# A vision tower in fp32: first attention on four row tiles, reordered T5 layers, regrouped last experts

## The chip, the cores and the metric

The kernel runs on the 8 cores of one Trainium2 chip. Every core runs the same program on its own two of sixteen images and needs nothing of the others. The metric is the device time of the slowest core, in microseconds. PE is TensorE, DVE VectorE, ACT ScalarE, POOL GpSimd, and SP issues the DMAs.

## What is computed

All of it is fp32. An image gives 64 patches, a class token makes 65 tokens of 192 features, and the core's two images make 130 columns.

```python
h = patch_embedding_with_two_layer_norms(x); h = concat([cls_tok, h])      # 65 tokens
h = h + taylor_attention(layer_norm(h))       # 12 heads of 16
h = h + t5_stack(layer_norm(h))               # 4 layers, 12 heads of 64, FFN 768
h = h + attention_with_196_shared_tokens(layer_norm(h))   # 12 heads of 16
h = h + relu2_experts(layer_norm(h))          # shared + 8 experts, sigmoid router, 2 chosen

# taylor_attention: phi(x) = [1, x/2, (x outer x)/(4*sqrt(2))]
A = einsum(q', k')                            # q', k' = phi(q), phi(k)
A_total = A * causal + A
y = (A_total @ v) / sum over keys of A_total  # the reference sums in features
out = y @ Wo
# t5_stack, layer i: RMS norms, h += softmax(q k^T + bias) v @ attn_o
#   y = relu(nx @ wi) @ wo; in layers 1 and 3 also
#   y += sum of the 2 best of 8 experts, softmax weight * (gelu(nx @ w1[e]) @ w2[e])
#   h += y
# relu2_experts: shared(x) + sum of 2 chosen of weight_e * square(relu(x @ w1[e])) @ w2[e]
```

## The kernel before

The features stand on the partitions, as a chunk of 128 (chunk 0) and one of 64 (chunk 1), and the 130 tokens on the free axis; `T` is 130, `N` is 65, `IMAGES` 2, `HEADS` 12, `HG` 4 heads in one of `NG` = 3 groups, `HP` = 32 rows to a head of 16. Every engine has its program written out by hand, one block per engine, and they meet in semaphores: an instruction signals with `then_inc`, another engine waits with `wait_ge`, or with `wait(engine, counter, layer, n)` for counters that go on from layer to layer. So the order of the work is the order of the code. `mm` (L1194) records every matmul, whose profile line is therefore L1195 everywhere. An fp32 matmul shows as two records in a trace; an order counts it once.

**Weights.** SP issues the DMAs in the order of `LOADS` (L73) into a ring of slots, and `PARTS` (L83) says how many issues one entry takes. An entry is waited for with `loaded(engine, name)` (L508). `a_o` is the output projection of the first attention.

**First attention.** PE writes k and q into banks 1 and 0 and the values into bank 2 (`keys_and_queries`, `values`, L1332 to L1335). DVE takes the rstd in and makes `k3` and `q3`. Then a block layout is made: for each group of four heads, `qz` holds on the 32 rows of head x the queries in columns x of the four blocks and zeros elsewhere; ACT copies one of the four (L671), DVE three (L920). A score matmul takes all 128 rows of `k3` and `qz` and gives four heads at once, 65 x 260, so there are six for three groups and two images, each with its own ACT square of 1 + qk/4 (L684) and its own DVE pass, which adds 1 and multiplies with the causal mask that doubles (L929). The values have an added column of ones, so each head's matmul of 17 columns gives contexts and their sum, with tokens on the partitions. DVE takes the reciprocals and multiplies (L933, L934), PE transposes into banks 3 and 4 (L1356, L1357), ACT and DVE copy these (L687, L937), `back` projects with four matmuls of `a_o` and DVE adds to the residual `hT` (L940). `keep_warm(n, bank)` (L1250) is n matmuls of no use on `mean_of`, which fill PE's waits; `ln_mean(1)` starts the next norm.

**T5 layer.** After the norm PE makes q and k (12 heads of 64, two to a chunk of 128 rows), and the values in four units, one for a half of the heads and an image; a value unit is a first-chunk matmul `values0(h, i)` and two half-row ones in `values1(i)`. `scores(layer, h)` (L1417) makes the 24 score matmuls of one half of the heads and both images in two parts of six, in which the row tiles of 64 alternate; the second part waits for the first one's completion (`s_part`). Per unit, DVE adds the bias (L972) and takes the maximum (L979), POOL subtracts it (L570), ACT takes the exponential (L710). ACT also writes the values with their scale from bank to `v` (L724). PE transposes a unit (`transposed`, L1394, L1398), DVE copies it (L1017), PE makes sums and contexts (`contexts`, L1401), ACT the reciprocals (L614, L616), DVE the product (L1022), then the output projection. The FFN follows with `project0` (first chunk) and `project1_both` (second chunk on two row tiles), `squares` being the moments of the next norm.

**Layers 1 and 3.** After the dense FFN's hidden part PE waits for `xn` (`g_xn`, two chunks from DVE L883), makes the gate's logits and goes on to the experts, two at a time (`two_up`, `two_down`).

**Last experts.** Eight experts lie in four pairs. Pair p has three columns groups of 130 in bank p + 1: expert 2p, expert 2p + 1, and the second chunks of both. First come the first-chunk matmuls of all pairs, then sixteen small ones with 64 rows (`TILES`), whose order alternates row tiles and banks, with waits in `r_tile`. ACT takes relu and square per pair (L828, L830), for which it waits for all sixteen. DVE makes the router's weights, `cwT` (L1181), and the product of the shared expert with the rstd (L1179). PE spreads the weights over the partitions with `sel` into `SPREAD_BANKS`, DVE multiplies per pair (L1185), PE projects down.

## Time and profile before

| | |
|---|---|
| median of 3 runs | 291.91 us (288.97 to 292.59) |
| the profiled execution | 291.36 us, span of its slowest core (core 4) 289.2 |
| spans of the cores 0 to 7 | 286.7, 286.3, 288.7, 289.1, 289.2, 286.0, 286.6, 287.2 |
| PE busy | 268.7 us, 93% of the span, 2710 records |
| weight loads of PE (beside its matmuls) | 230.7 us, 80% |
| DVE busy | 107.4 us, 37% |
| ACT busy | 107.3 us, 37% |
| POOL busy | 63.2 us, 22% |
| moved by DMA | 42.00 MB, 145 GB/s in the mean |

A busy time is the sum over an engine's instructions; the engines run beside each other, so these do not add up. The ends of matmuls are modelled, and a group of them ends some 0.2 us after its last one was issued. The table says which engine is nearly always busy; what an edit moves is to be read from the stretch in which it stands.

### The profile page before, as it was taken

How to read it: one execution, taken by the hardware profiler on the slowest of the kernel's cores; microseconds unless marked ns; L12 is line 12 of the kernel's file. 1: busy time of each engine (PE TensorE's matmuls, PEld its weight loads, DVE VectorE, ACT ScalarE, POOL GpSimd, SP SyncE). 2: the span in 40 equal slices, each digit the busy share in tenths (PEclk: the TensorE clock that was granted, in tenths of full speed). 3: DMA queues.
4: the chain of work that ended last, by engine and by line, in shares of the span. 5: the costliest groups of instructions: out<-in, count | busy, mean ns of one | idle time of the engine just before them, and what ended most of it. 6: DMA issues, size and time to landing. Idle time of an engine off the chain costs nothing.

```text
span 289.1 us, 7360 instructions; the slowest of 8 cores (286.0 to 289.2 us)
## 1 busy us (share of the span) xinstructions
PE 268.7 (93%) x2710; PEld 230.7 (80%) x2710; DVE 107.4 (37%) x294; ACT 107.3 (37%) x295; POOL 63.2 (22%) x82
## 2 busy tenths in 40 slices
PE   7999989998998999998999899999998979999895
PEld 7888975896688999987589668899997746788774
DVE  2436337334635312213733462530221465442431
ACT  2234136331733312402633173331241548871440
POOL 7200114110310322210411130032352024520000
PEclk9999999999999999999999999999999999999968
DMA  6999999996325699895419633348500000000000
GB/s 151 289 270 235 303 278 302 301 295 224 126 85 165 149 210 248 234 298 174 169 35 299 224 102 65 101 94 196 160 2 0 3 1 2 0 0 2 3 1 14
DMA packets 29138, 42.00 MB, mean 145 GB/s; under 512 B 13520, under 2 KB 21392, under 8 KB 29104
## 3 DMA queue, kind: packets, MB, share of 16 engines
q1 hardware_dynamic: 28960, 41.34, 49.7%
q8 instruction: 22, 0.36, 0.5%
q10 hardware_dynamic: 144, 0.20, 0.2%
q14 instruction: 12, 0.10, 0.1%
HBM read 41.43 MB, written 0.10 MB: 144 GB/s over the span
## 4 chain that ended last, share of the span: by engine, by line
PE 85%; issue 4%; DVE 3%; ACT 2%; DMA 2%; SPq 0%; DVEq 0%; ACTq 0%
PE bank L1195 81%; DMA ring<-in_weights 2%; PE bank L1398 2%; PE bank L1648 1%; DVE big L1017 1%; ACT big L795 1%; ACT qT L719 1%; DVE mx L1121 0%; DVE kz L1109 0%; DVE xn L883 0%; ACT rstd L614 0%; DVE ug L965 0%; DVE mx L1125 0%; ACT rstd L616 0%; DVE big L1185 0%
## 5 line engine op out<-in xcount | busy, mean ns | idle before, releaser
L1195 PE MATMUL bank<-big,ring 128*128 128x130 f32 (+1 forms) x640 | 67.9, 287 | 1.5 <-ACT big L828 0.8
L1195 PEld LDWEIGHTS bank<-big,ring 128*128 128x128 f32 (+1 forms) x640 | 61.7, 176 | 6.4 <-issue 4.4
L1195 PE MATMUL bank<-xn,ring 128*128 128x130 f32 (+1 forms) x384 | 35.2, 278 | 0.0
L1195 PEld LDWEIGHTS bank<-xn,ring 128*128 128x128 f32 (+1 forms) x384 | 33.4, 189 | 1.0
L589 POOL TENSOR_TENSOR big<-big 128x390 f32<-128x390 f32 x16 | 17.6, 1117 | 62.9 <-ACT big L768 31.5
L1195 PE MATMUL bank<-ug,ring 128*128 128x130 f32 (+1 forms) x288 | 28.7, 282 | 0.7 <-DVE ug L965 0.6
L1195 PEld LDWEIGHTS bank<-ug,ring 128*128 128x128 f32 (+1 forms) x288 | 25.7, 189 | 2.8 <-issue 1.8
L1075 DVE TENSOR_TENSOR big<-big 128x390 f32<-128x390 f32 x16 | 12.1, 769 | 42.2 <-ACT big L768 35.4
L768 ACT ACTIVATE big<-bank 128x390 f32<-128x390 f32 x32 | 13.7, 501 | 36.3 <-PE bank L1195 36.3
L1195 PE MATMUL bank<-mean_of 128*128 128x128 f32 x118 | 18.7, 311 | 1.6 <-DVE mean_half L845 1.6
L570 POOL TENSOR_TENSOR big<-big,mx 65x390 f32<-65x390 f32 x16 | 13.4, 835 | 29.8 <-DVE mx L979 29.8
L551 POOL TENSOR_SCALAR ug_next<-uT,vec 128x130 f32<-128x130 f32 x14 | 8.4, 616 | 49.4 <-DVE ug L965 43.9
L1195 PE MATMUL bank<-big,v 128*64 128x65 f32 (+2 forms) x264 | 19.1, 237 | 0.1
L1195 PEld LDWEIGHTS bank<-mean_of 128*128 128x128 f32 x118 | 16.9, 222 | 2.2 <-issue 2.1
L1195 PE MATMUL bank<-ring,ug 128*65 128x384 f32 (+1 forms) x64 | 17.8, 497 | 0.0
L1195 PEld LDWEIGHTS bank<-big,v 128*64 128x64 f32 (+2 forms) x264 | 16.3, 136 | 1.6 <-issue 0.4
L603 POOL TENSOR_TENSOR big<-big,sm 65x522 f32<-65x522 f32 x11 | 11.6, 1054 | 23.6 <-DVE sm L1132 23.6
L694 ACT ACTIVATE sq<-uT 128x130 f32<-128x130 f32 x16 | 4.8, 311 | 28.9 <-DVE uT L955 28.5
L710 ACT ACTIVATE big<-big 65x390 f32<-65x390 f32 x16 | 8.4, 523 | 18.7 <-POOL big L570 18.7
L1195 PEld LDWEIGHTS bank<-kz,qT 64*65 64x65 f32 (+1 forms) x204 | 8.5, 135 | 7.8 <-issue 7.0
L1195 PE MATMUL bank<-kz,qT 64*65 64x65 f32 (+1 forms) x204 | 11.1, 233 | 3.4 <-ACT qT L719 1.7
L1195 PE MATMUL bank<-big,kz 128*65 128x261 f32 x48 | 12.6, 392 | 1.4 <-ACT big L795 0.9
(193 smaller groups left out, 358.4 us busy)
## 6 DMA issues: line engine op xcount, KB each, us to landing
ring<-in_weights SPq DMA_DIRECT2D x51, 576.0 KB, 6.8
ring<-in_weights SPq DMA_DIRECT2D x19, 384.0 KB, 6.3
ring<-in_weights SPq DMA_DIRECT2D x10, 64.0 KB, 4.9
ring<-in_weights SPq DMA_DIRECT2D x4, 128.0 KB, 4.2
ring<-in_weights SPq DMA_DIRECT2D x1, 480.0 KB, 6.7
ring<-in_weights SPq DMA_DIRECT2D x1, 292.0 KB, 2.8
ring<-in_weights SPq DMA_DIRECT2D x6, 48.0 KB, 4.1
ring<-in_weights SPq DMA_DIRECT2D x3, 96.0 KB, 3.7
```

The costliest lines, as they stand in the source:

```text
L551: pool.tensor_scalar(ug_next[:, c, :], uT[:, c, :], vecs(gain, 2 * layer + c), None, ALU.mult).then_inc(n_next.sem, 1)
L570: return pool.tensor_tensor(p, p, x[:, i, h * HB:(h + 1) * HB].unsqueeze(2).broadcast_to([N, HB, N]), op)
L589: pool.tensor_tensor(x, x, over(cwb[:, e, :], FH), ALU.mult).then_inc(e_mulp.sem, 1)
L603: pool.tensor_tensor(p, p, x, ALU.mult).then_inc(b_nrm, 1)
L694: act.activation(sq[:, c, :], uT[:, c, :], ACT.Square).then_inc(n_sq.sem, 1)
L710: act.activation(P[:, h, i, :], P[:, h, i, :], ACT.Exp).then_inc(p_exp.sem, 1)
L719: act.activation(qT[:, h * FH:(h + 1) * FH, :], chunks(bank[:, h], FH), ACT.Copy).then_inc(q_ev.sem, 1)
L768: act.activation(hid[:, slot(e), s * FH:(s + 1) * FH, :], chunks(bank[:, (0, 4)[e % 2] + s], FH), ACT.Gelu).then_inc(e_act.sem, 1)
L795: last = act.activation(bP[:, i, h, 0:KEYS], bank[0:N, 2 * (u % AHEAD) + k, 0:KEYS], ACT.Exp, scale=rq[:, i:i + 1] if undivided(u) else 1. ...
L1075: dve.tensor_tensor(x, x, over(cwb[:, e, :], FH), ALU.mult).then_inc(e_muld.sem, 1)
L1195: return pe.matmul(dst, lhs, rhs, start=start, stop=stop)
L1398: last = pe.transpose(bank[0:N, u, k * N:(k + 1) * N], P[:, h, i, k * N:(k + 1) * N], ident[0:N, 0:N])
```

## The change

Four stages are rewritten, and one weight is loaded in another way and at another place.

1. **First attention.** The scores are taken directly from `q3` and `k3`, head by head on the 32 rows of that head: 24 matmuls in all, 12 to an image, and the four row tiles write four banks. There are no block copies and no clearing of `aP`. One ACT square and one DVE mask do an image, 65 x 780 each. Sums and contexts come in 32-column tiles, the sums from a matrix of ones, so that the features stand on the partitions at once: four and twelve matmuls for an image. ACT forms the reciprocal from logarithm and exponential (`power_of`, in the kernel before at L614 and L616), DVE multiplies. Transposes and their copies are gone. `a_o` gets rows of 32 to a head, so it is loaded in 24 issues for 5, six matmuls for four use it, and in `LOADS` it stands behind `v0`. The number and banks of the fillers change.
2. **T5 layers.** Both halves' first parts of the scores come before both second parts. Transposes of units 0 and 1 stand ahead of the second-chunk values. Contexts 0 stand ahead of transposes 3. ACT takes exponentials 0, 1, 2, values 0, exponential 3, values 1, values 3; DVE takes the values of unit 2.
3. **Layers 1 and 3.** The moments of the squares stand two matmuls earlier, within the second `project0`. The gates stand behind the first three matmuls of the first expert.
4. **Last experts.** Units are regrouped (`HIDDEN`): a unit holds the same half k of two experts' weights and the second chunks of another pair. All waits on `r_tile` are gone, and each pair of small matmuls signals a unit of ACT. The shared product is moved from DVE to POOL, the shared expert's second chunk behind the spreads.

```diff
-LOADS = ["tok", "a_qv", "a_k", "a_o"]
+LOADS = ["tok", "a_qv", "a_k"]
 for _l in range(LAYERS):
-    LOADS += [f"{_m}{_l}" for _m in ("q", "k", "v", "o", "oc", "wi", "wf")]
+    LOADS += [f"{_m}{_l}" for _m in ("q", "k", "v")] + ["a_o"] * (_l == 0) + [f"{_m}{_l}" for _m in ("o", "oc", "wi", "wf")]
...
+A_SCORES, A_Y, A_SUMS = (4, 0), (4, 6), (5, 7)
+V_DONE = ((v_act, 1), (v_act, 2), (v_dve, 1), (v_act, 3))
+HIDDEN = [((p, k), (p + 1, k), (p + k, 2)) for p in range(0, E // 2, 2) for k in range(2)]
...
@@ POOL @@
-            pool.memset(aP[:, :, :, :], 0.0).then_inc(c_v, 1)
...
+            pool.wait_ge(r_sqr, 1)
+            pool.wait_ge(r_rs, 1)
+            pool.tensor_tensor(r2[:, 0, 0:2, :], r2[:, 0, 0:2, :], over(rstd[:, :], 2), ALU.mult).then_inc(r_shared, 1)
...
@@ ACT, first attention @@
-            own_blocks(0, 1, q3, a_qa)
-            for u, (i, g) in enumerate(GROUPS):
-                act.wait_ge(a_s, u + 1)
-                act.activation(aP[0:N, i, g, :], bank[0:N, (3 + u) % 8, 0:HG * N], ACT.Square,
+            for i in range(IMAGES):
+                act.wait_ge(a_s, i + 1)
+                act.activation(aP[:, i].rearrange("p g (x q) -> p x g q", x=HG),
+                               bank[0:N, A_SCORES[i]:A_SCORES[i] + HG, 0:NG * N].rearrange("p x (g q) -> p x g q", g=NG), ACT.Square,
                                scale=DH ** -0.5, bias=ones[0:N, 0:1]).then_inc(a_sqr, 1)
-            act.wait_ge(a_yt, 1)
-            act.activation(ayT[:, 0, :], bank[:, 3, 0:T], ACT.Copy).then_inc(a_y0, 1)
+            for i in range(IMAGES):
+                act.wait_ge(a_z, i + 1)
+                power_of(aR[:, i, :], bank[:, A_SUMS[i], 0:NG * N], -1.0, 0.0, 1.0, a_r)
...
@@ ACT, T5 layer @@
-                exp(layer, 0)
-                exp(layer, 1)
+                for u in range(3):
+                    exp(layer, u)
                 values(0)
+                exp(layer, 3)
                 values(1)
-                exp(layer, 2)
-                values(2)
-                exp(layer, 3)
                 values(3)
...
@@ ACT, last experts @@
-                act.wait_ge(*((r_tile, 2 * E) if p else (r_up, 1)))
+                act.wait_ge(r_up, p + 1)
...
@@ DVE, T5 layer, behind transposed(1) @@
+                h, i = UNITS[2]
+                wait(dve, v_full, layer, 2 * i + h + 1)
+                dve.tensor_scalar(v[0:N, i, h * HB * DK:(h + 1) * HB * DK], bank[0:N, VBANK[h][i], 0:HB * DK], rcol[:, i:i + 1], None,
+                                  ALU.mult).then_inc(v_dve.sem, 1)
...
@@ PE, first attention @@
+            pe.wait_ge(a_qr, 1)
             pe.wait_ge(a_kd, 1)
+            for i in range(IMAGES):
+                if i:
+                    pe.wait_ge(a_vd, 1)
+                for g in range(NG):
+                    for x in range(HG):
+                        r = slice(x * HP, (x + 1) * HP)
+                        last = mm(bank[0:N, A_SCORES[i] + x, g * N:(g + 1) * N], k3[r, g, i * N:(i + 1) * N],
+                                  q3[r, g * T + i * N:g * T + (i + 1) * N], True, True)
+                last.then_inc(a_s, 1)
+            pe.wait_ge(a_sqr, 1)
             keep_warm(4, 7)
             for i in range(IMAGES):
+                pe.wait_ge(a_p, i + 1)
+                for x in range(HG):
+                    last = mm(bank[x * HP:(x + 1) * HP, A_SUMS[i], 0:NG * N], ones[0:N, 0:HP], aP[:, i, :, x * N:(x + 1) * N], True, True)
+                last.then_inc(a_z, 1)
+                for g in range(NG):
+                    for x in range(HG):
+                        last = mm(bank[x * HP:(x + 1) * HP, A_Y[i], g * N:(g + 1) * N], vz[0:N, i, g * HG + x, :],
+                                  aP[:, i, g, x * N:(x + 1) * N], True, True)
+                last.then_inc(a_y, 1)
+                keep_warm(3 - i, (7, 3)[i])
             w = loaded(pe, "a_o")
-            keep_warm(3, 7)
-            back("a", 5, w, ayT, 2)
-            keep_warm(3, 7)
+            keep_warm(4, 3)
+            pe.wait_ge(a_yd, IMAGES)
+            back("a", 0, w, ayT, NG)
+            keep_warm(3, 3)
             pe.wait_ge(a_res, 2)
...
@@ PE, T5 layer @@
-                wait(pe, q_ev, layer, 2)
                 for h in range(2):
                     wait(pe, k_ev, layer, h + 1)
-                    scores(layer, h)
+                    wait(pe, q_ev, layer, 2)
+                    scores(layer, h, 0)
+                for h in range(2):
+                    scores(layer, h, 1)
...
+                transposed(layer, 0)
+                transposed(layer, 1)
                 values1(0)
                 values1(1)
-                transposed(layer, 0)
-                for u in range(3):
-                    transposed(layer, u + 1)
+                transposed(layer, 2)
+                contexts(layer, 0)
+                transposed(layer, 3)
+                for u in range(1, 4):
                     contexts(layer, u)
-                contexts(layer, 3)
...
+                moe = layer in MOE_LAYERS
+                project0(wi, ug, 4, 0)
+                project0(wi, ug, 5, 1, (lambda: squares(layer, 1)) if moe else None)
...
+                        project0(w, xn, b, 0)
+                        if e == 0:
+                            gates()
+                        project0(w, xn, b + 1, 1)
...
@@ PE, last experts @@
-            TILES = [(0, 0), (1, 1), (2, 0), (3, 1), (1, 0), (0, 1), (3, 0), (2, 1)]
+            for p in range(E // 2):
+                for k in range(2):
+                    mm(bank[:, p // 2 * 2 + k + 1, p % 2 * T:(p % 2 + 1) * T], pairs[p][rows[k], 2 * D:2 * D + D0], xc[rows[k], 1, :],
+                       False, False)
+            for p in range(E // 2):
+                for k in range(2):
+                    last = mm(bank[rows[k], p + 1, 2 * T:3 * T], pairs[p][rows[k], 2 * D + D0:3 * D], xc[rows[k], 1, :], False, True)
+                last.then_inc(r_up, 1)
...
             pe.wait_ge(r_cws, 1)
...
+            pe.wait_ge(r_rel, 2)
+            chunk1(0, shared, stop=False)
```

PE in the first attention of the kernel before, from the values' projection (`ring,uT`) to the output projection (`big,ring`); `kz,qT` are the scores, `v,big` the contexts, `mean_of` the fillers:

```order
L1195 MATMUL bank<-ring,uT 65x192 x4
L1195 MATMUL bank<-mean_of 128x128 x4
L1195 MATMUL bank<-kz,qT 65x260 x6
L1195 MATMUL bank<-v,big 65x17 x24
L1195 MATMUL bank<-mean_of 128x128 x4
L1356 MATMUL bank<-cst,big 128x65
L1357 MATMUL bank<-cst,big 128x65
L1356 MATMUL bank<-cst,big 128x65
L1357 MATMUL bank<-cst,big 128x65
L1195 MATMUL bank<-mean_of 128x128 x3
L1195 MATMUL bank<-big,ring 128x130 x4
```

The same place after the change; `big,qT` are the scores of both images, `big,ones` the sums and `big,v` the contexts of one image:

```order
L1194 MATMUL bank<-ring,uT 65x192 x4
L1194 MATMUL bank<-big,qT 65x65 x24
L1194 MATMUL bank<-mean_of 128x128 x4
L1194 MATMUL bank<-big,ones 32x195 x4
L1194 MATMUL bank<-big,v 32x65 x12
L1194 MATMUL bank<-mean_of 128x128 x3
L1194 MATMUL bank<-big,ones 32x195 x4
L1194 MATMUL bank<-big,v 32x65 x12
L1194 MATMUL bank<-mean_of 128x128 x6
L1194 MATMUL bank<-big,ring 128x130 x6
```

Six score matmuls have become 24, the contexts have moved apart by image with fillers between them, and the four transposes are gone.

PE in a T5 layer before, from the keys to the contexts of unit 1; `ring,ug` are value matmuls, `kz,qT` the scores, `cst,big` the transposes (six to a unit), `big,ones` and `big,v` the contexts:

```order
L1195 MATMUL bank<-ug,ring 128x130 x18
L1195 MATMUL bank<-ring,ug 65x384
L1195 MATMUL bank<-kz,qT 65x65 x24
L1195 MATMUL bank<-ring,ug 65x384 x7
L1398 MATMUL bank<-cst,big 65x65 x12
L1195 MATMUL bank<-big,ones 64x195 x2
L1195 MATMUL bank<-big,v 64x65 x6
L1398 MATMUL bank<-cst,big 65x65 x6
L1195 MATMUL bank<-big,ones 64x195 x2
L1195 MATMUL bank<-big,v 64x65 x6
```

And after:

```order
L1194 MATMUL bank<-ring,ug 65x384
L1194 MATMUL bank<-kz,qT 65x65 x24
L1194 MATMUL bank<-ring,ug 65x384 x3
L1400 MATMUL bank<-cst,big 65x65 x12
L1194 MATMUL bank<-ring,ug 65x384 x4
L1400 MATMUL bank<-cst,big 65x65 x6
L1194 MATMUL bank<-big,ones 64x195 x2
L1194 MATMUL bank<-big,v 64x65 x6
L1400 MATMUL bank<-cst,big 65x65 x6
L1194 MATMUL bank<-big,ones 64x195 x2
L1194 MATMUL bank<-big,v 64x65 x6
L1194 MATMUL bank<-big,ones 64x195 x2
```

Three value matmuls now stand between scores and first transposes for seven, the other four behind the transposes of units 0 and 1; contexts 0 have moved ahead of transposes 3.

ACT in a T5 layer before, with what each waits for: L710 is an exponential, L724 the writing of a value unit:

```order
L710 ACTIVATE big<-big 65x390 [waits n_rc,p_sub]
L710 ACTIVATE big<-big 65x390 [waits p_sub]
L724 ACTIVATE v<-bank,rcol 65x384 [waits v_full] x2
L710 ACTIVATE big<-big 65x390 [waits p_sub]
L724 ACTIVATE v<-bank,rcol 65x384 [waits v_full]
L710 ACTIVATE big<-big 65x390 [waits p_sub]
L724 ACTIVATE v<-bank,rcol 65x384 [waits v_full]
```

And after, where these have the lines L717 and L731:

```order
L717 ACTIVATE big<-big 65x390 [waits n_rc,p_sub]
L717 ACTIVATE big<-big 65x390 [waits p_sub] x2
L731 ACTIVATE v<-bank,rcol 65x384 [waits v_full]
L717 ACTIVATE big<-big 65x390 [waits p_sub]
L731 ACTIVATE v<-bank,rcol 65x384 [waits v_full] x2
```

The exponential of unit 2 has moved ahead of all values, and one writing of values has left ACT.

## Rows read from the trace of the kernel before

**Rows 1.** The page, clock granted to PE by slice, and the chain by engine.
```profile
PEclk9999999999999999999999999999999999999968
...
PE 85%; issue 4%; DVE 3%; ACT 2%; DMA 2%; SPq 0%; DVEq 0%; ACTq 0%
```

**Rows 2.** Cores: span and mean granted clock.
```profile
core 4: 289.2 us, clock 0.988
core 5: 286.0 us, clock 1.000
```

**Rows 3.** Timeline of the first attention: start, duration, engine, line, operation, out<-in, count, [idle before].
```profile
21.75 0.55 DVE L915 TENSOR_TENSOR big<-bank,ln_rstd 128x390 f32<-128x390 f32 x1
...
23.80 2.82 PE L1195 MATMUL bank<-kz,qT 128*65 128x260 f32 x12 [0.24 <-DVE kz L920]
...
24.52 2.67 ACT L684 ACTIVATE big<-bank,ones 65x260 f32<-65x260 f32 x6 [1.59 <-PE bank L1195]
...
25.10 1.73 DVE L929 SCALAR_TENSOR_TENSOR big<-big,cst 65x260 f32<-65x260 f32 x4 [0.97 <-ACT big L684]
...
31.29 1.13 PE L1195 MATMUL bank<-big,ring 128*128 128x130 f32 x8
32.26 0.83 PE L1195 MATMUL bank<-mean_of 128*128 128x128 f32 x6
32.97 0.46 PE L1195 MATMUL bank<-hT,mean_of 128*128 128x130 f32 x2
...
33.49 1.28 PE L1195 MATMUL bank<-mean_of 128*128 128x128 f32 x10
```

**Rows 4.** Timeline of T5 layer 0, from its scores to its contexts.
```profile
41.45 0.57 PE L1195 MATMUL bank<-kz,qT 64*65 64x65 f32 x12 [0.44 <-ACT qT L719]
...
42.18 0.93 PE L1195 MATMUL bank<-kz,qT 64*65 64x65 f32 x24 [0.16 <-PE bank L1195]
...
43.80 3.59 PE L1195 MATMUL bank<-ring,ug 128*65 128x384 f32 x14
...
45.19 0.53 ACT L710 ACTIVATE big<-big 65x390 f32<-65x390 f32 x1 [4.00 <-POOL big L570]
...
45.88 0.20 PEld L1195 LDWEIGHTS bank<-ring,ug 64*65 64x65 f32 x4 [0.60 <-issue]
...
46.38 0.53 ACT L710 ACTIVATE big<-big 65x390 f32<-65x390 f32 x1 [0.66 <-POOL big L570]
...
48.81 0.55 PE L1195 MATMUL bank<-big,ones 128*64 128x195 f32 x4 [0.57 <-DVE big L1017]
...
52.46 0.55 PE L1195 MATMUL bank<-big,ones 128*64 128x195 f32 x4
```

**Rows 5.** Timeline of layer 1, between its dense FFN and its experts.
```profile
84.47 0.72 ACT L694 ACTIVATE sq<-uT 128x130 f32<-128x130 f32 x2 [2.34 <-DVE uT L955]
...
85.74 0.39 PE L1195 MATMUL bank<-sq,mean_of 128*128 128x130 f32 x2
...
87.39 0.50 DVE L883 TENSOR_TENSOR xn<-ug,rstd 128x130 f32<-128x130 f32 x2 [2.35 <-ACT rstd L616]
...
88.14 0.61 PE L1195 MATMUL bank<-vec,xn 128*65 128x8 f32 x8 [0.92 <-DVE xn L883]
```

**Rows 6.** Timeline of the last experts.
```profile
274.22 0.50 ACT L828 ACTIVATE big<-bank 128x390 f32<-128x390 f32 x1 [3.27 <-PE bank L1195]
...
276.32 1.65 PE L1195 MATMUL bank<-cwT,sel 32*128 32x130 f32 x24 [0.17 <-DVE cwT L1181]
...
277.72 1.97 DVE L1185 TENSOR_TENSOR big<-big,bank 128x390 f32<-128x390 f32 x4 [1.54 <-PE bank L1195]
```

**Rows 7.** SP's issues: of a_o, of the spreads; then the page's DMA line.
```profile
6.32 3.88 SPq L487 DMA_DIRECT2D ring<-in_weights  x6
...
37.82 1.57 SPq L494 DMA_DIRECT2D sel<-in_spreads  x4
...
ring<-in_weights SPq DMA_DIRECT2D x10, 64.0 KB, 4.9
```

More of the change, by code:

```diff
@@ L82 @@
 LOADS += ["b_sc", "b_k", "b_q", "b_o", "shared"] + [f"pair{_p}" for _p in range(E // 2)]
-PARTS = {"a_qv": 3, "a_o": 5, "b_sc": 3, "b_o": 3, "shared": 8, **{f"pair{_p}": 3 for _p in range(E // 2)}}
+A_O_PARTS = 5 * HG + HG
+PARTS = {"a_qv": 3, "a_o": A_O_PARTS, "b_sc": 3, "b_o": 3, "shared": 8, **{f"pair{_p}": 3 for _p in range(E // 2)}}
 OUTS = {name: k for k, name in enumerate(["a", *(f"{_m}{_l}" for _l in range(LAYERS) for _m in "of"), "b", "r"])}
@@ L1404, in contexts @@
                 wait(pe, pt_ev, layer, u + 1)
-                wait(pe, v_ev, layer, u + 1)
+                wait(pe, V_DONE[u][0], layer, V_DONE[u][1])
                 p = PT[:, h, i, :]
```

179 lines of the change are left out of this document (66 added, 113 removed).

## The prediction

> **What bounds the kernel now.** I read the page first, then the clocks of the cores, then the timeline of each of the four places that the change touches, and the DMA issues last. The chain that ended last runs over PE for 85% of the span, and another 4% is "issue", the restart of PE after a wait; DVE has 3% and ACT 2% of it [rows 1]. So this is a PE-bound program with short stalls, and an edit is worth what it takes out of PE's own sequence: records of matmuls, or idle time between them. The fp32 matmul with 128 weight columns and 130 moving columns has two records; five of them take 1.28 us and three 0.83, so one more costs 0.22 us [rows 3]. The second thing to see is the end. In the last two slices PE's granted clock stands at 0.6 and 0.8 [rows 1], core 4 shows a mean clock of 0.988 and a span of 289.2, core 5 a clock of 1.000 and 286.0 [rows 2]. The slow cores lost about 3 us there to the lower of the clock's two levels (1.2 instead of 2.4 GHz). That is worth as much as the whole change, and it decides more of the range than any edit.
>
> **The change, part by part.** All times are of core 4, whose execution took 291.36 us at a span of 289.2; the median of the three runs shown is 291.91, so 0.55 is added at the end.
>
> *First attention.* Before, q3 is ready at 21.75 + 0.55 = 22.30; the block copies of q hold the scores back to 23.80, and the output projection starts at 31.29, the mean of the next norm at 32.97 [rows 3]. After, the copies, the reciprocals on DVE, the transposes and the two copies behind them are gone. Scores of image 0 can start 0.24 after q3, at 22.55. They are 12 matmuls, 24 records, on four row tiles. With two row tiles the 24 records of the T5 scores take 0.93 [rows 4], of which I put 0.21 down to the drain and 0.72 to issue; with four I take 0.4, between 0.36 and 0.72. With 0.22 of drain ACT starts at 23.25. Its square now has 780 columns: it had 260 in 2.67 / 6 = 0.45, and 390 columns take 0.50 at the end [rows 3, 6], about 1 ns a column more, so 0.93 (at most three old ones, 1.35). DVE's mask has 780 for 260 in 0.43 [rows 3]: 0.97, at most 1.29. That puts image 0's probabilities at 25.25, and image 1's at 26.3. PE restarts at 25.5, sums and values 0.75 (16 matmuls, four column tiles, same bounds as the scores), three filler matmuls 0.66, image 1's sums and values until 27.85. Then ACT's Ln and Exp with handovers (to 28.5), DVE's product (0.36), PE's restart: 29.2. The six fillers in between end at 29.25, so the filler covers the wait almost exactly. The projection starts at 29.3 and has six matmuls for four, 0.44 more: the mean at 29.3 + 1.68 + 0.44 = 31.4 for 32.97. **Gain 1.55**; with every upper bound at once 0.1, with every lower one 1.9.
>
> *The weight a_o.* It comes in 24 issues for 5, and in the queue it stood ahead of q0 and now stands behind v0. Its old issues cost 3.88 / 6 = 0.65 us of SP's queue, the four small ones of the spreads 1.57 / 4 = 0.39 [rows 7]. The row's first issue, at 6.32, is the one ahead of it; with that and q0, k0 and v0 the queue is at 6.32 + 4 x 0.65 = 8.9, so the last part is issued between 18.3 and 24.5, and 4.9 later (the pieces of 64 KB [rows 7]) it has landed: between 23.2 and 29.4. PE wants it at 27.9, with the four fillers behind it. I take 25, no cost. The Trainium skill ("DMA: Bandwidth & Descriptors", section Bandwidth) says transfers under 64 KB are dominated by descriptors; these are of 8 to 48 KB. By that rule the late end is the likelier one, and the sum would be up to 1.5 us less; what the weights behind a_o lose is idle slack either way.
>
> *T5 layers (four times).* Before, the scores run as 6, a wait, 12, a wait, 6: from 41.45 the first six issue in 0.36 and the next start at 42.18, a stall of 0.37, and such a one again ahead of the last six, and the values begin at 43.80 [rows 4]. After, both first halves come ahead of both second halves, the semaphore is long set, and the values begin at 43.05: 0.75 us of PE are saved. But DVE's first unit is released by the same last record as before (its matmuls issue from 42.19 in both), so the chain DVE, POOL, ACT is not moved, and its second exponential still ends at 46.38 + 0.53 = 46.91 [rows 4]. Here the cover goes: the three first-chunk values end at 45.13, the transposes of unit 0 wait for the exponential that ends at 45.72, restart at 45.97 (0.84 idle), those of unit 1 wait until 47.15 (0.8 idle). Before, the seven value matmuls lay over all that, until 43.80 + 3.59 = 47.39. Behind the transposes come the four second-chunk values (from 45.88 before, 1.43 without the last one's drain), at 47.6 to 49.03, transposes of unit 2 until 49.5, contexts 0 from 49.54 for 48.81 [rows 4]. The rest is contexts 0, transposes 3, contexts 1 and 2, and it has one stall less than before (0.57 ahead of contexts 0). Contexts 3 wait for DVE's copy of unit 3, which stands behind DVE's context 0, which waits for ACT's reciprocal, and ACT is in values 3 until 50.5: copy 51.7 to 52.27, contexts 3 at 52.52 for 52.46 [rows 4]. So the 0.75 are eaten: **loss 0.06 a layer, 0.25 in four**. What is queued behind the waits on PE is everything, so any lateness of ACT shows in full. Bounds: 0.1 gained a layer if contexts 3 do not wait, 0.6 lost if ACT's values and reciprocals do not overlap their neighbours.
>
> *Experts of layers 1 and 3.* The moments of the squares started at 85.74 behind six matmuls, now behind four, but no sooner than the squares are there: ACT ends them at 84.47 + 0.72 = 85.19, and PE restarts 0.25 after another engine, as behind xn (87.39 + 0.50 to 88.14), so at 85.45 to 85.5, 0.25 earlier. The gates waited for both halves of xn, PE idle 0.92 until 88.14 [rows 5]; now three matmuls on the first half go first, 0.21 earlier. All of the following stage is PE without a stall. **Gain 0.47 each, 0.95**; bounds 0 and 1.1.
>
> *Last experts.* ACT waited for the last of sixteen small tiles and started unit 1 at 274.22 after 3.27 idle [rows 6]. Regrouped by row half, unit 1 needs only the first pair of third parts: four records in, not sixteen, and two order waits of 0.13 are gone. That releases ACT at 273.15, and the three later units follow it, ACT being the slower. PE's spreads began at 276.32, DVE's products at 277.72 [rows 6]; both hang on ACT's units and move with them. POOL's product takes some 1 us if POOL needs twice DVE's 1.97 / 4 [rows 6]; its inputs are there before PE has begun the third parts, and PE wants it only behind all of them, over 2 us later. I cost it at nothing; without that cover it would be 0.5 more. **Gain 1.05**. The Trainium skill ("TensorEngine Tiling (Array Packing)", Restrictions) says that different row tiles cannot write one bank at the same time, and the third parts now do just that, two row halves into one bank in turn; before, neighbours had different banks. If they ran one after the other, each of the four pairs would take 0.22 more, the first relu 0.2 more, and the gain would be 0.85. Bounds 0.2 and 1.2.
>
> Sum: -1.55 + 0.25 - 0.95 - 1.05 = -3.3. On its own execution 291.36 - 3.3 = 288.1; on the median **288.6 us**.
>
> **Rivals.** (a) *The clock's fall at the end goes away.* The last stage gets denser, and PE's wait ahead of the experts' output is shorter; core 5 shows that the full clock can stay. For it speaks that only some cores fall; against, that PE still has four stalls there, and small tiles. By cores 4 and 5 the fall costs about 2.8 [rows 2], less where another core is then the slowest: 288.6 - 2.6 = 286.0, faster by just over 2%. (b) *The layers give back more.* At the loss of 0.5 a layer the total is 288.6 + 1.8 = 290.4, and with a_o late 291.9: no change. (c) *Slower than before: the clock falls in the middle.* The new waits of PE, 0.8 and 0.8 within 2.1 us, come four times, and the first attention has tiles of 32 rows and 32 columns only. For it: the fall at the end came where small tiles and waits meet [rows 1, 6]. Against: waits of 0.57 and 0.92 are there before, and the clock stood at full speed. Each fall costs what the one at the end costs, 2.8; from two on the change is slower: 288.6 + 5.6 = 294.2. (d) *a_o late alone:* up to 290.1. That the change does nothing at its places can't be: the order on every engine is another one.
>
> **How the numbers follow.** The forecast as summed (286.8 to 290.0 as its own range) has 0.56, (a) 0.18, (b) 0.12, (d) 0.08, (c) 0.06. The range of 285.4 to 291.2 leaves out the worst of (b), all of (c) and the far side of (a). About 2% is what a measurement of this kernel tells from no change; 2% faster is 286.1, 2% slower 297.7. Faster: most of (a) and a tail of the forecast, 0.17. Slower by 2% needs four falls: 0.03. The rest, 0.80, is within 2%.
>
> **What would show it.** In the profile after: the first attention's projection at 29.3, with the wait ahead of it under 0.2 and no DMA as its releaser; T5 scores in one group of 48 records without idle, then two idles of about 0.8 ahead of the transposes, released by ACT, and a stage from first score to output projection as long as before within 0.1; the gates' group behind six records and 0.9 of idle reduced to 0.4 to 0.5; ACT's unit 1 about 1.05 sooner after the shared relu. Wrong would be: ACT's 780-column square above 1.2 us, contexts 3 later than 53.0, a clock under 1 ahead of 270, or no fall at the end at all.

## The result, and the profile after

The changed kernel takes **289.27 us** in the median, the one before 291.65; the ratio is 0.9915, with a 95% interval of 0.9888 to 0.9941. So it is faster by 2.4 us, or 0.85%, clear of noise and less than 2%. The forecast was 288.6, within 285.4 to 291.2. The time lies inside the range, 0.7 above its middle; the way to it was another one, and the larger part of what follows is on that. Now and then an execution of any of these kernels is in a slower state (one of the changed kernel took 313.54 us, with four cores at a clock of 0.935 or less); such executions stay in the medians of time here and below, and are left out of the ratios, the spans and the counts of cores.

The page of the profiled execution (290.32 us): its span, PE's granted clock in 40 slices, and the chain by engine.

```profile
span 288.6 us, 7462 instructions; the slowest of 8 cores (281.7 to 288.6 us)
...
PEclk9999997999999999999999977999999999999989
...
PE 82%; DVE 5%; issue 4%; ACT 3%; DMA 3%; POOL 1%; SPq 0%; DVEq 0%; ACTq 0%; POOLq 0%
```

Against [rows 1], PE's clock is below its full level in three places instead of one: in slice 7 (near 47 to 50 us), in slices 24 and 25 (170 to 177), and at the end. The first and second of these lie in the attention of T5 layers 0 and 3; a stretch of lower clock is called a fall below. The cores, by span and mean granted clock:

```profile
core 0: 288.6 us, clock 0.976
core 1: 281.7 us, clock 1.000
...
core 4: 285.8 us, clock 0.988
```

Core 1 stayed at the full clock throughout and took 281.7; in the kernel before, a core at the full clock took 286.0 [rows 2]. The same program took core 0, with its falls, 288.6. By stretch (start and end; length, busy time of PE, weight loads, DVE, ACT and POOL with their counts; then the granted clock, DMA's share and GB/s), core 0 has:

```profile
40.00:56.00 16.00, 14.26 (x168) 9.97 (x168) 8.46 (x17) 6.62 (x16) 3.34 (x5) 0.89 0.95 239
...
159.00:180.00 21.00, 19.35 (x207) 14.33 (x207) 9.41 (x19) 7.77 (x20) 3.33 (x4) 0.84 0.34 123
180.00:265.00 85.00, 81.15 (x746) 69.01 (x745) 30.70 (x89) 37.96 (x117) 23.84 (x22) 1.00 0.19 53
265.00:283.00 18.00, 17.17 (x172) 15.53 (x172) 6.74 (x28) 6.41 (x18) 0.69 (x1) 0.91 0.01 2
```

0.89 and 0.84 are stretches with T5 attention in them, 0.91 the last stage; between, in 85 us of experts and second attention, the clock is full. In this profile seven of eight cores have a fall in a T5 layer; in the profile before none has.

To compare the work itself, core 1 is used, where no fall disturbs it, beside core 4 before, whose clock was full up to the last experts. Between the same marks:

| stretch | before | after | difference | forecast |
|---|---|---|---|---|
| first attention: values' projection to mean of the next norm | 11.79 | 10.63 | -1.16 | -1.55 |
| that mean to the scores of layer 0 | 8.48 | 8.38 | -0.10 | 0 |
| T5 attention of layer 0: scores to output projection | 11.84 | 11.83 | -0.01 | +0.06 |
| layer 1: output projection to transposes of the expert weights | 11.83 | 11.46 | -0.37 | -0.47 |
| second attention: mean to the last norm's mean | 38.92 | 38.30 | -0.62 | 0 |
| last norm's mean to the spreads | 11.54 | 10.45 | -1.09 | -1.05 |

With the 0.10 or 0.11 ahead of the scores four times and the experts' 0.37 twice, this is 4.1 us less at the full clock, for 3.3 forecast. (The whole spans at the full clock, 281.7 and 286.0, differ by 4.3.)

The first attention (timeline, core 1, columns as in [rows 3]; here and below, a last row can end with its window before its group does, and only its start is used):

```profile
21.79 0.58 PE L1194 MATMUL bank<-big,qT 32*65 32x65 f32 x24
...
22.50 1.85 ACT L689 ACTIVATE big<-bank,ones 65x780 f32<-65x780 f32 x2 [2.80 <-PE bank L1194]
...
23.52 1.90 DVE L929 SCALAR_TENSOR_TENSOR big<-big,cst 65x780 f32<-65x780 f32 x2 [0.93 <-ACT big L689]
...
28.55 1.51 PE L1194 MATMUL bank<-big,ring 128*128 128x130 f32 x12
...
30.57 0.29 DVE L937 TENSOR_TENSOR hT<-hT,bank 128x130 f32<-128x130 f32 x1 [0.78 <-PE bank L1194]
...
31.00 0.46 PE L1194 MATMUL bank<-hT,mean_of 128*128 128x130 f32 x2 [0.28 <-DVE hT L937]
```

The scores of an image are 24 records in 0.58; ACT's square takes 1.85 / 2 = 0.93 and DVE's mask 0.95 for an image, as forecast from a nanosecond a column. The projection starts 8.18 after the values' projection (forecast 8.12). Then 2.45 pass until the mean, for 1.68 before [rows 3], with a wait of 0.28: the second residual starts 0.50 after PE signalled it.

T5 layer 0, the same core:

```profile
39.38 1.65 PE L1194 MATMUL bank<-kz,qT 64*65 64x65 f32 x48 [0.33 <-ACT qT L726]
...
40.96 2.15 PE L1194 MATMUL bank<-ring,ug 128*65 128x384 f32 x6
...
43.81 0.54 PE L1400 MATMUL bank<-cst,big 65*65 65x65 f32 x6 [0.70 <-ACT big L717]
...
44.99 0.54 PE L1400 MATMUL bank<-cst,big 65*65 65x65 f32 x6 [0.64 <-ACT big L717]
...
51.21 1.05 PE L1194 MATMUL bank<-big,ring 128*128 128x130 f32 x7
```

The 48 records of the scores are one group, and PE waits 0.70 and 0.64 ahead of the transposes (0.84 and 0.8 forecast). Layer 1 between its dense FFN and its experts, against [rows 5]:

```profile
83.14 0.46 PE L1194 MATMUL bank<-sq,mean_of 128*128 128x130 f32 x2
...
84.87 0.50 DVE L888 TENSOR_TENSOR xn<-ug,rstd 128x130 f32<-128x130 f32 x2 [2.02 <-ACT rstd L624]
...
85.52 0.91 PE L1194 MATMUL bank<-xn,ring 128*128 128x130 f32 x6 [0.38 <-DVE xn L888]
...
86.27 0.59 PE L1194 MATMUL bank<-vec,xn 128*65 128x8 f32 x8
```

The last experts, against [rows 6]:

```profile
267.32 0.69 POOL L611 TENSOR_TENSOR big<-big,rstd 128x260 f32<-128x260 f32 x1 [13.70 <-ACT big L835]
...
269.31 0.50 ACT L833 ACTIVATE big<-bank 128x390 f32<-128x390 f32 x1 [2.19 <-PE bank L1194]
...
271.39 1.47 PE L1194 MATMUL bank<-cwT,sel 32*128 32x130 f32 x24 [0.55 <-DVE cwT L1180]
...
272.78 1.98 DVE L1184 TENSOR_TENSOR big<-big,bank 128x390 f32<-128x390 f32 x4 [1.53 <-PE bank L1194]
```

ACT's first relu of a pair stands 8.37 behind the mean of the norm, for 9.44 before; spreads and products follow by the same amount.

### The profile page after: what moved, and what is told of

It reads as the page before. It is cut to its first block, busy times and chain, and to the rows that moved or that the text cites. A ratio compares the mean times of both kernels' runs of the same rounds, so it can differ in the third digit from the quotient of the medians.

```text
span 288.6 us, 7462 instructions; the slowest of 8 cores (281.7 to 288.6 us)
## 1 busy us (share of the span) xinstructions
PE 268.0 (93%) x2766; PEld 228.9 (79%) x2766; DVE 107.2 (37%) x287; ACT 105.2 (36%) x289; POOL 62.3 (22%) x81
## 4 chain that ended last, share of the span: by engine, by line
PE 82%; DVE 5%; issue 4%; ACT 3%; DMA 3%; POOL 1%; SPq 0%; DVEq 0%; ACTq 0%; POOLq 0%
PE bank L1194 77%; DMA ring<-in_weights 3%; PE bank L1400 2%; DVE big L969 2%; PE bank L1656 1%; POOL big L574 1%; DVE mx L976 1%; ACT qT L726 1%; ACT big L717 1%; ACT big L800 1%; DVE mx L1122 0%; DVE kz L1110 0%; ACT big L689 0%; DVE xn L888 0%; ACT rstd L622 0%
## 5 line engine op out<-in xcount | busy, mean ns | idle before, releaser
L1194 PE MATMUL bank<-big,v 128*64 128x65 f32 (+3 forms) x312 | 21.0, 246 | 0.1
L1194 PEld LDWEIGHTS bank<-big,v 128*64 128x64 f32 (+3 forms) x312 | 18.3, 144 | 2.5 <-issue 0.4
L1194 PE MATMUL bank<-ring,ug 128*65 128x384 f32 (+1 forms) x64 | 19.4, 541 | 0.0
L1400 PEld LDWEIGHTS bank<-cst,big 65*65 65x65 f32 x96 | 7.8, 154 | 12.0 <-issue 11.7
L717 ACT ACTIVATE big<-big 65x390 f32<-65x390 f32 x16 | 8.4, 525 | 20.8 <-POOL big L574 20.8
L1400 PE MATMUL bank<-cst,big 65*65 65x65 f32 x96 | 9.9, 246 | 5.3 <-ACT big L717 5.3
```

Source lines behind the costliest of these rows:

```text
L717: act.activation(P[:, h, i, :], P[:, h, i, :], ACT.Exp).then_inc(p_exp.sem, 1)
L1194: return pe.matmul(dst, lhs, rhs, start=start, stop=stop)
L1400: last = pe.transpose(bank[0:N, u, k * N:(k + 1) * N], P[:, h, i, k * N:(k + 1) * N], ident[0:N, 0:N])
```

## The experiments

Each stands beside runs of the kernel before on the same chip; as the chips differ (e1 to e4 ran on one, e5 to e12 on another), kernels are compared by their ratio and by what their full-clock span is below that of the kernel before beside them. e11 and e12 were run once, for their rows. The full-clock span is the median over cores whose mean clock was 1.000; what the slowest core has above it, in the median of the runs, is the price of falls (and of chance); the last column counts cores whose mean clock was 0.995 or less.

| kernel | time, us | ratio to before | full-clock span | slowest core above it | cores with falls |
|---|---|---|---|---|---|
| before (beside e5 to e8) | 291.9 | | 286.2 | 3.9 | 49 of 136 |
| changed | 289.27 | 0.9915 [0.9888, 0.9941] | 281.9 | 5.5 | 128 of 152 |
| e1 layers as before | 287.05 | 0.984 [0.9809, 0.9872] | 283.3 | 2.1 | 15 of 48 |
| e2 layers with fillers | 287.95 | 0.9868 [0.9827, 0.9909] | 283.3 | 2.6 | 15 of 40 |
| e3 only score order new | 285.95 | 0.9769 [0.9722, 0.9817] | 281.6 | 2.2 | 10 of 32 |
| e4 only value order new | 288.17 | 0.9875 [0.9822, 0.9928] | 282.9 | 2.4 | 8 of 40 |
| e5 layers alone | 292.93 | 1.0041 [1.0006, 1.0075] | 285.4 | 5.4 | 68 of 72 |
| e6 first attention alone | 288.50 | 0.9902 [0.9865, 0.9938] | 285.1 | 1.7 | 14 of 88 |
| e7 as e3, last experts old | 286.36 | 0.9823 [0.9756, 0.9891] | 282.1 | 2.5 | 7 of 32 |
| e8 tail fillers | 282.80 | 0.9712 [0.967, 0.9754] | 280.3 | 0.8 | 1 of 48 |
| e9 one more DVE instruction | 283.44 | 0.9745 [0.966, 0.983] | 280.3 | 1.6 | 7 of 32 |
| e10 changed, tail fillers | 287.86 | 0.9886 [0.9841, 0.9931] | 282.1 | 4.0 | 59 of 80 |

The kernel before has 286.7 at the full clock beside e1 to e4 and 286.1 beside e9 to e12. Of the times, those of e3, e5 and e10 lie where they were expected, and e4's on the border of its two cases; e1's is 0.05 and e2's 1.0 above, and e6, e7, e8 and e9 are 1.7, 0.6, 0.7 and 0.4 below.

**Where the falls in the layers come from.** In e1 everything of the T5 attention is put back in the changed kernel:

```diff
-                for h in range(2):
-                    wait(pe, k_ev, layer, h + 1)
-                    wait(pe, q_ev, layer, 2)
-                    scores(layer, h, 0)
-                for h in range(2):
-                    scores(layer, h, 1)
+                wait(pe, q_ev, layer, 2)
+                for h in range(2):
+                    wait(pe, k_ev, layer, h + 1)
+                    scores(layer, h)
...
+                values1(0)
+                values1(1)
                 transposed(layer, 0)
-                transposed(layer, 1)
-                values1(0)
-                values1(1)
-                transposed(layer, 2)
-                contexts(layer, 0)
-                transposed(layer, 3)
-                for u in range(1, 4):
+                for u in range(3):
+                    transposed(layer, u + 1)
                     contexts(layer, u)
+                contexts(layer, 3)
```

> The changed kernel with everything in the attention of the T5 layers put back: order of scores, values, transposes, contexts, ACT's order and DVE's share of the values. Theory A: the falls of PE's clock inside the layers (at 46 to 50, 75 to 78, 140 to 145 and 169 to 177 us of the profiled execution) come from the two new waits of PE ahead of the transposes. Then no core falls before 270, spans at full clock stay at 281.7 (the two orders differ by 0.05), only the falls of the last stage stay, and the time is 285.5 to 287 for 289.3. Theory B: the falls come from the shorter first attention or the denser expert stages. Then they stay where they are and the time is 289.3 within 1.

No core of e1's profile falls before 275, its slowest core lies 2.1 above the full clock for 5.5, and the time is 287.05. It is 2.2 faster than the changed kernel with a full-clock span that is 1.4 longer, for 0.05 expected (four starts of the scores 0.11 later, the chip's 0.5, and a late DVE instruction, of which below). Since only the layers differ, what the slowest core lost to falls in them is the 5.5 less these 2.1, some 3.4 us. e5 is the other way round, the kernel before with the new layers only.

> The kernel before with the T5 attention of the changed one and nothing else of it. Theory A (the waits ahead of the transposes make the clock fall, wherever the rest comes from): at full clock the span is that of the kernel before, 286 to 286.7, less 0.4 for four score starts that come 0.1 sooner; falls of 3.4 us or more in layers of at least three cores; time 292.5 to 295 for 291.9, not faster. Rival: the layers need the denser expert stages or the shorter first attention around them to fall; then no falls in the layers and 291.5.

It is slower than the kernel before by 0.4%. Its profiled execution was one of its longest (295.02 us). By cores, and three stretches of core 5, the first attention and the attention of layers 1 and 2:

```profile
core 1: 293.5 us, clock 0.965
...
core 3: 285.2 us, clock 1.000
```

```profile
22.00:40.00 18.00, 17.74 (x159) 16.28 (x159) 7.17 (x22) 5.51 (x16) 1.40 (x1) 0.91 0.93 263
...
66.00:85.00 19.00, 17.35 (x191) 12.51 (x191) 8.74 (x18) 7.43 (x19) 3.34 (x4) 0.82 0.43 137
131.00:150.00 19.00, 16.90 (x183) 12.20 (x184) 8.61 (x19) 6.75 (x17) 4.54 (x6) 0.91 0.49 167
```

Core 3 never fell and has 285.2; core 1 has 293.5. All others have falls in the layers, and 68 of 72 cores of the timed runs are at 0.995 or less. So the new order makes falls in the layers by itself, whatever stands around it. The first row shows one more thing: cores 1, 2 and 5 also fall in the first attention, near 29 to 33 us, and its code there is that of the kernel before. Two cores of e11, which has that first attention too, do the same. In all, 5 of the 24 profiled cores with the old first attention fall there, and none of the 88 with the new one, for all its small tiles. e2 fills the two waits:

```diff
+                wait(pe, p_add, layer, 1)
+                keep_warm(3, 0)
                 transposed(layer, 0)
+                wait(pe, p_add, layer, 2)
+                keep_warm(2, 1)
                 transposed(layer, 1)
```

> The changed kernel with fillers in PE's two new waits: three matmuls on mean_of ahead of the transposes of unit 0 and two ahead of those of unit 1, each behind the DVE pass that reads the bank. Theory A: the work on the path is the same within 0.1 a layer, the waits go from 0.70 and 0.64 to under 0.25, and the falls in the layers are gone: 285.5 to 287. If what matters is that so many small matmuls lie in one stretch, and not the waits, the falls stay: 289.3. If fillers push the transposes, up to 0.2 a layer more, at most 0.8.

```profile
42.95 0.83 PE L1194 MATMUL bank<-mean_of 128*128 128x128 f32 x6
...
43.81 0.54 PE L1400 MATMUL bank<-cst,big 65*65 65x65 f32 x6
...
44.18 0.66 PE L1194 MATMUL bank<-mean_of 128*128 128x128 f32 x4
...
44.99 0.54 PE L1400 MATMUL bank<-cst,big 65*65 65x65 f32 x6
```

The transposes stand where they stood (core 4: 4.44 and 5.62 behind the first score, as in the changed kernel, 4.43 and 5.61), the idle time ahead of them is gone from the rows, and no core falls in a layer. So it is PE's idle time there, and not the small tiles. The full-clock span is 1.4 longer, though, 0.5 of it the chip's: from the output projection of layer 0 to the scores of layer 1 the cores need 0.1 to 1.3 more than in the changed kernel, with PE idle for up to 0.99 within the FFN's first projection and nothing in the profile that released it. That stall is not explained here.

e3 and e4 each take one half of the layers' change.

> The changed kernel where of the T5 edits only the order of the scores stays (both first parts, then both second parts); values, transposes, contexts, ACT and DVE as in the kernel before. The values then begin 0.75 sooner, all seven end 0.75 sooner, and PE waits once, about 0.7, ahead of the transposes at their old time. Theory A with idle time as the cause: a layer as long as before within 0.1; few falls or none, 285.5 to 287.5. If the scores without stalls are what makes the clock fall: falls as in the changed kernel, 289.

> The changed kernel where of the T5 edits the order of the scores is put back, and values, transposes, contexts, ACT and DVE stay new. PE then has its two stalls of 0.4 in the scores again and the wait ahead of the transposes of unit 0 nearly goes, that ahead of unit 1 stays at 0.64. The idle time between scores and the second transposes is the same in sum (1.3 to 1.5). Theory A with idle time in sum as the cause: falls stay, 288 to 289.5. If the two long waits are what counts, they become rarer, 286 to 288.

Neither has a fall in a layer in its profile (2.2 and 2.4 above the full clock), and 10 of 32 and 8 of 40 cores with falls are as few as in e1. So it takes both edits. In e4 PE still waits 0.64 ahead of the transposes of unit 1 and has the two stalls in the scores, by the text above as much idle time in sum as in the changed kernel; so that sum does not decide, and the two long waits close together do. Why they do is not shown. But e3 does more than was expected of it (core 3):

```profile
39.85 1.65 PE L1191 MATMUL bank<-kz,qT 64*65 64x65 f32 x48 [0.33 <-ACT qT L725]
...
41.44 3.59 PE L1191 MATMUL bank<-ring,ug 128*65 128x384 f32 x14
...
44.95 1.05 PE L1397 MATMUL bank<-cst,big 65*65 65x65 f32 x12
...
46.83 0.55 PE L1191 MATMUL bank<-big,ones 128*64 128x195 f32 x4 [0.82 <-DVE big L1015]
...
51.31 1.92 PE L1191 MATMUL bank<-big,ring 128*128 128x130 f32 x13
```

From the first score to the output projection it has 11.46 for 11.84. The seven value matmuls end 0.75 sooner and the transposes start 5.10 behind the first score, for 5.86 before; the exponential of unit 0 had ended by then. Full clock and time are the best of the four. (Two of its six executions took 290.2 all the same, each with one core at a clock of 0.970.)

**First attention, last experts, gates, order of waits.** e6 has the changed first attention and nothing else.

> The kernel before with the first attention of the changed one (and its a_o) and nothing else of it. From the values' projection to the mean of the next norm 10.64 for 11.80, so 1.15 less at full clock, and no new falls of the clock: 290.2 to 291.2 for 291.9. Rival: the tiles of 32 rows and columns make the clock fall near 25 to 32 us; then 292 or more.

The 1.1 at the full clock is there. The time fell by 3.4, since cores with falls went from 49 of 136 to 14 of 88. The rival, that small tiles make the clock fall, is refuted: the new first attention is the one without falls. A part of the difference is, as far as mean clocks tell, that those of the old one are gone: cores with a mean clock of 0.982, lower than the 0.988 that a fall at the end alone leaves [rows 2], went from 15 of 136 to 1 of 88. The others (34 of 136 and 13 of 88) became rarer too, with the last stage's code unchanged, and nothing here says why. e7 is e3 with the old last experts.

> As e3_only_score_order_new, but with the last experts of the kernel before (grouping by pair, waits on r_tile, shared product on DVE). From the mean of the last norm to the end of PE 1.1 us longer than in e3 at full clock (10.71 + 6.90 + 0.83 for 17.35), time 287.0 to 287.5 for 285.95 if falls of the clock are as frequent in both. Rival: the regrouping also makes falls at the end more frequent; then the time is nearer, 286.5 or less.

From the last norm's mean to the end of PE it has 18.45 and e3 17.36, so the regrouping is worth 1.09, as in the changed kernel's trace. The full-clock span is 4.1 below the kernel before for e3's 5.1, which agrees. The ratios, 0.9823 and 0.9769, have intervals that overlap, so whether falls are as frequent in both stays open. In e12 the gates are again ahead of the experts (rows of core 1).

> As e3_only_score_order_new, with the gates again ahead of the experts and behind both halves of xn; the squares stay early. From xn (DVE) to the expert weights' transposes 5.62 for 5.57, the forecast's 0.22 a layer would be 5.79. The traces of the changed kernel say 0.05.

```profile
84.17 0.50 DVE L889 TENSOR_TENSOR xn<-ug,rstd 128x130 f32<-128x130 f32 x2 [2.02 <-ACT rstd L623]
...
84.81 0.61 PE L1191 MATMUL bank<-vec,xn 128*65 128x8 f32 x8 [0.37 <-DVE xn L889]
```

From DVE's xn to the transposes of the expert weights this takes 5.50, and e3 with late gates 5.57. Late gates cost 0.07; all of the experts' gain is that of the squares. (Two cores of e12 ran most of 14 us of the second attention at half clock, so its time of 291.05 measures nothing here; one core of e7 has a shorter fall there. Why the clock falls there now and then is open.) e11 exchanges two waits in the kernel before:

```diff
-                wait(pe, q_ev, layer, 2)
                 for h in range(2):
                     wait(pe, k_ev, layer, h + 1)
+                    wait(pe, q_ev, layer, 2)
```

> The kernel before, with only the two waits ahead of the scores exchanged: first that for DVE's keys, then that for ACT's queries, which come last. If it is the order of the waits that made the scores of the changed kernel start 0.11 sooner in each layer, the idle time ahead of them goes from 0.44 to 0.33 and the four layers give 0.45 together. Rival: it came from the first attention's end; then 0.44 stays.

```profile
40.06 0.57 PE L1195 MATMUL bank<-kz,qT 64*65 64x65 f32 x12 [0.33 <-ACT qT L719]
```

0.33 for 0.44 [rows 4]: that is the 0.11 a layer that nobody had forecast.

**The end, and a late DVE instruction.** e8 is e3 with fillers in two waits of the last stage, and one instruction of no use on DVE:

```diff
             last.then_inc(r_cwt, 1)
+            keep_warm(2, 7)
             pe.wait_ge(r_cws, 1)
...
+            keep_warm(1, 5)
             for p in range(2):
                 pe.wait_ge(r_mul, p + 1)
...
+            dve.memset(top[:, 0, 0:1], 0.0)
             dve.wait_ge(a_k, 1)
```

> As e3_only_score_order_new, with two fillers ahead of PE's wait for cwT, one ahead of its wait for the first product, and one DVE instruction of no use ahead of the first attention. If the falls at 273 to 278 come from PE's waits there (0.55, 0.18 and 0.26), they become rare, and the slowest core is 281.5 to 283 for 283.8: time 283.5 to 285. Of DVE's instruction that starts 0.50 after its release instead of 0.10 (its 27th in every kernel with the new first attention): if the place goes by the number of DVE's instructions ahead, the late one is now the residual of chunk 0 (L937 of the changed kernel, first of two), and the mean of the next norm starts 0.3 sooner; if it goes by what it does, it stays at the second.

```profile
269.44 0.66 PE L1192 MATMUL bank<-mean_of 128*128 128x128 f32 x4
...
270.15 1.30 PE L1192 MATMUL bank<-cwT,sel 32*128 32x130 f32 x24
```

```profile
core 2: 279.7 us, clock 1.000
...
core 4: 280.7 us, clock 1.000
```

Fillers end as the spreads start, nothing is pushed, and all eight cores kept the full clock. The time is 282.80, 2.9% under the kernel before, where e3 is 2.3% under. e9 leaves the fillers out and keeps the DVE instruction.

> As e8_tail_fillers without its three fillers: e3_only_score_order_new with the one DVE instruction of no use. At full clock the span is that of e8, 280.3 within 0.2 (the fillers lie in waits). The falls at 273 to 278 come back if the fillers were what kept them away: some cores 1.7 or more longer, slowest core 282 to 283, time 283.8 to 285. Rival: it was the shift by one DVE instruction that moved the falls away; then all cores stay at full clock and the time is 282.8.

```profile
core 0: 279.5 us, clock 1.000
...
core 7: 282.2 us, clock 0.994
```

Core 7 has a fall at 273 and 282.2. The fillers give 0.6 on the same chip, and the cores with falls go from 7 of 32 to 1 of 48; the full-clock span is 280.3 in both. The DVE instruction gives 0.7 at the full clock: against the kernel before beside them, that span is 5.1 less in e3 and 5.8 in e9 (the intervals of the two ratios overlap). In every kernel with the new first attention and without this instruction, DVE's 27th (the second residual) starts 0.50 after its release, on all eight cores. With one more ahead, e8 has on core 4:

```profile
28.61 1.51 PE L1192 MATMUL bank<-big,ring 128*128 128x130 f32 x12
...
30.23 0.29 DVE L939 TENSOR_TENSOR hT<-hT,bank 128x130 f32<-128x130 f32 x1 [0.39 <-PE bank L1192]
...
30.67 0.46 PE L1192 MATMUL bank<-hT,mean_of 128*128 128x130 f32 x2
```

Released at 30.14, it starts at 30.23, and the mean follows 10.24 behind the values' projection for 10.64. The expectation named two places for the late start, this residual and the one before; neither has it. The second attention is 0.36 shorter than e3's, where another late start of DVE (0.52, its 211th) has gone too. e10, last, puts the fillers of the last stage alone into the changed kernel.

> The changed kernel with the three fillers of the last stage and nothing else. The falls in the layers stay, those of the last stage go: the full-clock span stays 281.8, the slowest core 284 to 286.5, time 286 to 288 for 289.3. Rival: falls in the layers are also thinned out or the last stage's do not count because the slowest core is one with falls in the layers; then 289.

No core of its profile falls in the last stage, six have falls in the layers, and the time is 1.4 us less; the ratios' intervals (0.9841 to 0.9931 and 0.9888 to 0.9941) overlap. The slowest core lies 4.0 above the full-clock span for 5.5, and most of what is left is the layers', since that is where six of the profile's cores fall.

## Why the prediction was right, and where it was not

- **Bound and reading.** PE's own sequence decides, and at the full clock gains in it showed in full: 4.1 us.
- **First attention, forecast -1.55, measured -1.16.** Up to the start of the projection each number held within 0.1. The term that failed is "the mean at 29.3 + 1.68 + 0.44": the two more matmuls cost 0.38 (1.51 for 1.13), and DVE's late start, of which the forecast knew nothing, another 0.39 (2.45 from the projection to the mean, and 2.06 in e8 without it). e8 has 10.24 in all, so the work is worth the 1.55 of the forecast.
- **a_o.** Forecast between 23.2 and 29.4, taken as 25: on core 4 the last part landed at 25.0, and PE wants it only behind its contexts, which end near 28. Slack went from some 15 us to 3, at no cost. The Trainium skill's page "DMA: Bandwidth & Descriptors" (Bandwidth), by which the forecast held the late end the likelier, is not borne out here: 25.0 is near the early end. By the page after, the parts of 48 KB landed in 3.1 for the 4.9 of the 64 KB pieces before [rows 7], and SP's queue, at 0.56 an issue, was what took long:

```profile
ring<-in_weights SPq DMA_DIRECT2D x10, 48.0 KB, 3.1
```

- **T5 layers, forecast +0.06 each, measured -0.01, and the step that failed.** The stage was as long as before, with the waits where they were put. The failing steps are two. "So the 0.75 are eaten" blamed the chain of DVE, POOL and ACT; e3 shows that this chain leaves 0.38 a layer if the values keep their place, so it is the new order of the values that gives them back. And "loss 0.06 a layer" counted idle time of PE as free when the stage does not get longer. It was not: with 1.3 us of waits close together, falls in the layers became common, and the slowest core lay 5.5 above the full-clock span, and 2.1 without them (e1). That was rival (c), given 0.06, and "a clock under 1 ahead of 270" was one of the prediction's own signs of being wrong. Its mechanism was there, on seven cores of eight, though only by the waits; the small tiles of the first attention, which it named beside them, made no fall. Its price was too high. A short fall costs some 2.0 (cores at 0.994 took 283.9 for 281.9), not the 2.8 that was read off the end of the kernel before, where the clock stayed low for some 7 us (277.5 to 284 on core 4) and not for 3 to 4; all falls in the layers together cost the slowest core 3.4, and that ate a part of the gain and not all of it.
- **Experts, forecast -0.47 each, measured -0.37.** The squares gave 0.43 for 0.25 forecast, the gates -0.07 for the 0.22 (e12): with the squares early, xn came 0.33 sooner anyhow, and PE's restart on the first half was 0.65 behind DVE's start, for 0.64 with the gates first.
- **Last experts, forecast -1.05, measured -1.09.** ACT's units set it, as said; POOL's product took 0.69 and hid. The rule on row tiles in one bank ("TensorEngine Tiling (Array Packing)" of the Trainium skill, Restrictions and Gotchas), which would have left 0.85, is not borne out by a loss here.
- **Second attention, forecast 0, measured -0.62.** The diff does not touch it. In the kernel before, a DVE and an ACT instruction there start 0.36 and 0.28 late on every core; in the changed one they do not, and PE's two waits for them are 0.20 for 0.56 and 0.41 for 0.69.
- **The sum.** Errors met: the work gave 4.1 for 3.3, and falls took 1.6 more than before (5.5 for 3.9), where the forecast had them unchanged. 4.1 - 1.6 = 2.5, and 2.4 was measured. The 1.6 is itself a difference: 3.4 more in the layers and 1.8 less elsewhere (e1's 2.1 for 3.9), in the first attention and at the end. That the time came within 0.7 of the forecast is luck to this extent, though the range was wide enough to hold either error alone (287.8 and 290.2). Rival (a), no falls at all, is what e8 all but reached, by another order and fillers, and not the change itself.

## What to carry to other kernels

Idle time of the bounding engine is not free just because the stage stays as long: where two waits of 0.7 us follow each other, look at the granted clock of every core and fill them with work that ends before the release; three fillers in the last stage's waits cost nothing here, while the five a layer of e2 came with a stall that is not explained. Read gains from a core that kept its clock, and losses from the slowest core; the metric holds both. When edits come in a bundle, try each half: here the score order alone is worth more than both orders together.

## What the runs showed that was not expected

- One and the same DVE instruction starts some 0.4 us later than its release allows, on every core, and which one depends on the instructions ahead of it, though not by a plain count. One instruction of no use ahead of the first attention took it away there and gave 0.40. What makes the instruction late is open.
- Of two waits ahead of PE's scores, the one that is fulfilled last should stand last: 0.11 us in each of the four layers.
- The clock's falls in the layers came with two waits of 0.6 to 0.7 and busy PE between; with either half of the new order they did not. The Trainium skill ("TensorE: Matmul & The Clock Gate", Part 1) puts the clock down to how busy PE has been. Two pairs that differ in fillers alone agree: e2 and the changed kernel (no core of e2's profile falls in a layer, for seven of eight) and e8 and e9 (1 of 48 cores with falls for 7 of 32).
- The first attention of the kernel before has falls of its own (5 of 24 profiled cores), which its one profile ahead of the prediction did not show, and the new one has none (0 of 88). So a profile of eight cores is too few to say where a kernel falls. How often falls at the end come also changed with edits far ahead of it (e6), and that stays open.
